# Attention maxima dealt to phases by score and value columns, with the ones matmuls left out of the planned phase length

### What is the reference?

```python
scores = jnp.einsum('bqhd,bkhd->bhqk', q, k) * SM_SCALE      # 32 heads, 8 key groups, head size 32
scores = jnp.where(mask[None, None], scores, jnp.finfo(scores.dtype).min)
probs = jax.nn.softmax(scores, axis=-1)
ctx = jnp.einsum('bhqk,bkhd->bqhd', probs, v).reshape(B, S, HIDDEN)
```

### What was edited?

The planned time of a phase counts the columns of its value matmuls once, whatever the role; before, the phases whose sum TensorE takes counted them twice, for the ones matmuls. Only `place_maxima` uses this time. No instruction is added or removed: chunks are issued in other phases.

```diff
     columns = sum(end - start for _, start, _, end in pieces)
     scores = sum(4 * max(0.118, 0.00045 * (end - start)) for _, start, _, end in pieces)
-    return scores + 0.0017 * columns * (2 if role == WEIGHED else 1) + 0.35
+    return scores + 0.0017 * columns + 0.35
```

### What does the profiler show before the change?

How to read it: one execution, slowest core, us unless ns; L and a number is a source line. 1 busy time by engine, 2 the same in 40 slices (tenths; PEclk the granted TensorE clock), 3 DMA queues, 4 the chain that set the end, 5 groups by cost and what they waited for, 6 DMA issues and landing times. The chain is left out here.

```text
span 3240.9 us, 51499 instructions
## 1 busy us (share of the span) xinstructions
PE 3104.2 (96%) x18656; PEld 2167.5 (67%) x18656; DVE 2035.0 (63%) x4894; ACT 1359.2 (42%) x3047; POOL 1733.7 (53%) x1059
## 2 busy tenths in 40 slices
PE   6999999799999999999999999999879999999997
PEld 5888888555555555555555555555469998888886
DVE  7677775566666666666666666666335555555554
ACT  3222222156666666666666666666611111111121
POOL 2222222268887887878787888788712222222221
PEclk9999999789999999999999999999989999999999
DMA  5333332413213222223112321231262222222221
GB/s 178 119 117 122 131 111 79 131 31 81 64 32 74 74 57 62 57 68 77 47 52 67 81 64 31 72 77 38 59 207 80 78 79 79 78 78 78 79 78 39
DMA packets 213901, 259.90 MB, mean 80 GB/s; under 512 B 48144, under 2 KB 131472, under 8 KB 213648
## 3 DMA queue, kind: packets, MB, share of 16 engines
q1 hardware_dynamic: 213648, 256.61, 27.9%
HBM read 165.78 MB, written 90.24 MB: 79 GB/s over the span
## 5 line engine op out<-in xcount | busy, mean ns | idle before, releaser
L1023 ACT ACTIVATE probs<-ps_s 128x512 f32<-128x512 f32 (+3 forms) x2368 | 974.7, 499 | 531.8 <-PE ps_s L1149 495.7
L963 POOL TENSOR_TENSOR total<-total,probs 128x2048 f32<-128x2048 f32 (+6 forms) x288 | 809.4, 2811 | 29.4 <-POOL total L963 5.9
L1149 PE MATMUL ps_s<-qp,kp 97*128 97x512 f32 (+3 forms) x2368 | 764.1, 371 | 11.0 <-DMA qp<-max_row 4.5
L1149 PEld LDWEIGHTS ps_s<-qp,kp 97*128 97x128 f32 x2368 | 420.5, 190 | 313.6 <-ACT probs L1023 173.1
L1072 DVE CUSTOM_DVE_ANT_0 masked<-ps_d,mask_diag 128x512 bf16<-128x512 f32 (+3 forms) x686 | 432.4, 636 | 209.0 <-PE ps_d L1117 192.0
L1167 PE MATMUL ps_o<-probs,v_a 128*32 128x512 f32 (+6 forms) x4736 | 474.9, 493 | 39.3 <-POOL probs L934 15.5
L1117 PE MATMUL ps_d<-kp,qp 96*128 96x512 f32 (+3 forms) x1196 | 468.8, 399 | 19.8 <-DMA ident_sb<-ident_dram 15.9
L1076 DVE TENSOR_REDUCE part_max<-ps_d 128x1 f32<-128x512 f32 (+1 forms) x510 | 316.9, 621 | 171.1 <-PE ps_d L1117 168.8
L1373 POOL TENSOR_TENSOR rstd<-var_eps,minus_half_f 128x1 f32<-128x1 f32 x96 | 52.9, 551 | 550.1 <-DVE var_eps L1445 550.1
L324 POOL TENSOR_TENSOR swapped<-swapped,cos_sin 128x512 f32<-128x512 f32 x80 | 128.9, 1611 | 352.7 <-DVE swapped L413 352.7
L954 POOL TENSOR_TENSOR total<-probs 128x1536 f32<-128x1536 f32 (+1 forms) x64 | 275.1, 4298 | 67.1 <-ACT probs L1023 61.7
(11 more groups left out here) (136 smaller groups left out, 5285.3 us busy)
## 6 DMA issues: line engine op xcount, KB each, us to landing
qp<-q_hi SPq DMA_DIRECT2D x128, 256.0 KB, 3.9
xin<-x_dram SPq DMA_DIRECT2D x32, 512.0 KB, 4.1
q_hi<-hi SPq DMA_DIRECT2D x64, 256.0 KB, 2.0
q_lo<-lo SPq DMA_DIRECT2D x64, 256.0 KB, 2.4
qp<-q_lo SPq DMA_DIRECT2D x64, 256.0 KB, 4.7
o_all<-o_sb SPq DMA_DIRECT2D x64, 256.0 KB, 3.2
ctx_t<-o_all SPq DMA_DIRECT2D x32, 512.0 KB, 6.4
inv<-inv_sums SPq DMA_DIRECT2D x128, 128.0 KB, 6.0
```

Source lines behind the costliest of these rows:

```text
L963: pool.tensor_tensor(into[:, :, start:end], into[:, :, start:end], probs[gs % 4][:, :, start:end], ALU.add).then_inc(added, 1)
L1023: last = act.activation(probs[gs % 4][:, h, start:end], ps_s[tile % 3][:, start:end], ACT.Exp)
L1149: mm = pe.matmul(ps_s[tile % 3][:, start:end], kp[w // UPB % 2][0:3 * HD + 1, key * P:(key + 1) * P], qp[w % 4][0:3 * HD + 1, h, start:end ...
```

### What were the times without the change?

| | |
|---|---|
| median of 3 runs | 3242.99 us (3241.14 to 3244.86) |
| profiled execution, its own time | 3242.61 us |
| its span | 3240.9 us |
| TensorE (PE) busy in the span | 3104.2 us, 96% |
| VectorE (DVE) | 2035.0 us, 63% |
| ScalarE (ACT) | 1359.2 us, 42% |
| GpSimd (POOL) | 1733.7 us, 53% |

### Faster or slower?

Run time stayed within half a per cent, down by 0.45%.

| | before | after |
|---|---|---|
| median | 3242.99 us | 3227.59 us (3226.08 to 3232.47, 5 runs) |
| ratio | | 0.9955, 95% interval 0.9941 to 0.9970 |
| profiled execution, its span | 3240.9 us | 3227.9 us |

The account below looks back on a forecast made before the run. TensorE was taken to set the pace in attention, 97.5% busy. Filling waits for GpSimd's masks gains 5 to 8 us, less 1 us for VectorE's banks, rounded to 6: 3243 - 6 = 3237 us, range 3222 to 3252.

Parts of the forecast that it names:

- faster as the likeliest case: Whole kernel: faster by over 0.2% chance 0.43, within 0.2% 0.33, slower by over 0.2% 0.24.
- the same work, so only waits can move: TensorE in attention: the change removes no instruction and leaves its work equal, so time moves only by its waits.
- the chunks come from the phases with ones matmuls: Dealing of chunks: phases with ones matmuls lose about a fifth of their five or so, others gain about an eighth.
- estimated at 0.25 us: TensorE's time for one added chunk, some 0.25 us, estimated from the pitch of neighbouring matmuls.
- the waits the trace shows are small, so that little can move: TensorE's matmuls in attention: waits of 15.5 and 13.2 us behind GpSimd's triangle masks, 2.1 us behind VectorE's maxima.
- the chunks come from phases that don't wait: Phases with ones matmuls: the chunks moved into the short first unit leave phases where TensorE does not wait.
- the gain at the start of a unit: Short first unit: one to one and a half more chunks fill the mask wait, 0.3 to 0.5 us in 15 groups.
- 1 us off for more chunks against VectorE's banks: Chunk banks: 1 us taken off the gain for more chunks against the three banks that VectorE frees.
- the way named to a slower kernel, 3260 us: Short phases without ones matmuls: all three banks wait for VectorE, 0.1 us in half of 464 phases adds 23 us.

### Why was the prediction right, and where its reason was not?

The forecast was 3237 us with a range of 3222 to 3252 us, faster as the likeliest case. The kernel took 3227.59 us: direction and range hold, but the gain is 15.4 us where 6 us were expected, and most of it has another cause. That the time fell inside the range is in part luck.

**The main cause.** Attention runs over 16 groups of 29 phases; a phase computes the scores of one or two slices of keys and multiplies the exponents of the phase before it by the values. A chunk is a block of scores that TensorE computes for the maxima alone, between the other matmuls. TensorE has three PSUM banks for score tiles, freed by ScalarE, and three for chunks, freed by VectorE. With five or six chunks in the phases whose sum TensorE takes (those with ones matmuls), it waited for VectorE; with three in the others, it waited for ScalarE. The more even counts of after shorten both waits. Shown by relieving the engines: with VectorE's reductions halved, the same change of the dealing gains 4.0 us instead of 15.4 us; with ScalarE's exponents halved, 8.9 us. In each group the gain falls from 1.04 to 0.39 us and to 0.49 us. The two losses add up to 1.20 us, more than the whole gain, so the shares can't simply be added: relieving either engine alone takes away a good half of the gain, and how the two divide it stays open.

**Right: the same work, so only waits can move.** TensorE's 18656 matmuls are the same and its weight loads take 56.60 and 56.83 us in one group. Right too: the chunks come from the phases with ones matmuls, and one costs about 0.23 us where TensorE doesn't wait, estimated at 0.25 us. Their number was put too low: the prediction had these phases lose about a fifth of their chunks and the others gain about an eighth. They lost 13 of 48 in each group (27%), and the others went from 72 to 85 (18%).

**The step that failed: that the waits the trace shows are small, so that little can move.** It read 15.5, 13.2 and 2.1 us from the list of the waits of TensorE's matmuls. The waits that mattered are not on that list: they stand as busy time, since a matmul's end is modelled and a matmul that waited for its bank is drawn longer (0.50 us instead of 0.40 us for 512 columns). In one group TensorE's busy time fell from 102.80 to 101.73 us for the same work, and its idle time stayed at 2.62 us. The list of its weight loads' waits in the kernel before does have them: from 700 to 2300 us they stood 156.4 us behind ScalarE's exponents ahead of scores, and 86.6 us behind VectorE's reductions ahead of chunks (ten rows). That is more than was lost: the load that stood 0.40 us for the fifth of six chunks did so mostly while the matmul before it, drawn from 1689.38 to 1689.77 us, was under way. With this step went the premise that the chunks come from phases that don't wait: a chunk that left saved 0.24 us, but only 0.14 us with VectorE's reductions halved.

The Trainium skill (Perfetto Trace Analysis, Identifying Performance Opportunities) says that the busy share of the matmuls is no good measure of how close TensorE is to its best, and to judge by the matmuls' share of the peak rate and by the weight loads' busy share instead. The trace agrees: with TensorE busy with matmuls for 97.53 us in a stretch of 100 us, the weight loads were busy for 53.19 us, and the kernel still got faster by taking waits away. The same section of the Trainium skill says that equal gaps that repeat can mean too little SBUF or PSUM for the next tile. Here the waits are for three and three PSUM banks and repeat in every group, but as gaps of the weight loads and not of the matmuls, and no run here had more banks.

**Wrong: the gain at the start of a unit (512 queries of four heads, 3 to 10 phases), 5 to 8 us, by waits for GpSimd's masks.** The wait that the chunks were to fill hardly moved: 15.5 us before and 13.9 us after for the mask of the first phases. The first unit did take two more chunks at almost no cost (0.00 and +0.07 us in its first two phases), which is worth about 0.4 us in a group, the 0.3 to 0.5 us forecast. But with GpSimd's additions halved, where the wait for that mask is gone (the phase that held it falls from 3.14 to 2.29 us), the two chunks still cost only 0.00 and +0.08 us; with ScalarE's exponents halved they cost 0.13 and 0.18 us. So the room was mostly ScalarE's, and the size of this term came out by luck. And GpSimd takes away from the gain: one phase with ones matmuls waits for another mask in both dealings and lasts 3.10 us with five or three chunks, so its two chunks were given away for nothing; its value matmul now stands idle for 1.12 us instead of 0.49 us, and TensorE's waits for that mask grew from 13.2 to 23.3 us. With GpSimd's additions halved that phase gains 0.64 us, and the change is worth 26.0 us.

**Wrong in sign: 1 us off for more chunks against VectorE's banks.** In places it was so: the first phase of the last unit rose by 0.43 us with a sixth chunk, and by nothing with VectorE's reductions halved. That was also the way named to a slower kernel, 3260 us. But the phases that lost chunks had been worse, and over all VectorE's banks were a gain.

### What carries over to other kernels?

When work is spread as filler between the tiles of the engine that sets the pace, a more even number per tile can beat an even share of time, as it did here: a crowded tile waits for the engine that drains the filler, a sparse one for the engine that drains the tile. In a trace that repeats, compare the length of each section and the rows of the weight loads, not only the list of the matmuls' waits: waits shorter than the drawn tail of a matmul (0.17 us here, 0.40 drawn against 0.23 from start to start) are inside the busy time. And before a filler is taken out of a phase, see whether that phase waits for something else anyway; in such a phase it was free.

### What was not expected of the hardware?

Behind the first group of attention, TensorE's clock fell to its lower level twice in the profiled run of after, and not in that of before (within the first group it fell there too: 0.83 granted from 680 to 690 us). Busy times and granted clock in the run of after, and a row of its timeline, around the first of the two:

```profile
858.00:860.00 2.00, 0.88 (x7) 0.28 (x10) 1.64 (x6) 1.16 (x5) 2.00 (x2) 0.95 0.00 0
```

```profile
859.56 1.75 PE L1167 MATMUL ps_o<-probs,v_a 128*32 128x512 f32 x8 [1.12 <-POOL probs L939]
```

```profile
860.00:864.00 4.00, 4.00 (x23) 1.45 (x16) 0.14 (x1) 0.58 (x3) 3.78 (x4) 0.60 0.00 0
```

From 840 to 860 us the granted clock is 1.00 on the mean (2.4 GHz) and TensorE 94% busy, but in the last 2 us it is busy for 0.88 us only: it stands 1.12 us for GpSimd's mask, in the phase with ones matmuls that gave up two chunks for nothing. Over the next 4 us the mean is 0.60, that is, mostly the lower level of 1.2 GHz, and the eight value matmuls take 1.75 us, against 1.07 us at the same place of the tenth group. The second fall comes behind the same wait, at 965.57 us, again after 1.12 us. So do both falls in the run with the dealing of after and VectorE's reductions halved (1156.80 and 1365.13 us, after 1.15 us each). With the dealing of before this wait was 0.49 us, and no group behind the first had such a fall. In the other groups of after the same 1.12 us passed without one, so what sets it off stays open.

The two groups that hold such a dip took 106.29 and 106.07 us where their neighbours take 104.35 us, so a dip costs 1.7 to 1.9 us. The two are part of why the profiled spans differ by 13.0 us and not by 16.6 us; whether the other runs of after had them, no trace shows.
